# Attention scores of two heads in the two row halves of TensorE, the maximum's split on GpSimd, and the loop over heads written out

### What does this kernel compute?

```python
def _mha(x, wq, wk, wv, wo, bias):
    q = (x @ wq).reshape(b, s, H, dh)
    k = (x @ wk).reshape(b, s, H, dh)
    v = (x @ wv).reshape(b, s, H, dh)
    scores = jnp.einsum('bqhd,bkhd->bhqk', q, k) / np.sqrt(dh) + bias
    a = jax.nn.softmax(scores, axis=-1)
    o = jnp.einsum('bhqk,bkhd->bqhd', a, v).reshape(b, s, dm)
    return o @ wo
...
nx = _ln(x, ln1_g, ln1_b) * (1 + sc_m[:, None, :]) + sh_m[:, None, :]
o1 = _mha(nx, grid_wq, grid_wk, grid_wv, grid_wo, gb)   # gb = -|i - j|
o2 = _mha(nx, reg_wq, reg_wk, reg_wv, reg_wo, rb)       # |i - j| <= 1
o3 = _mha(nx, ent_wq, ent_wk, ent_wv, ent_wo, eb)       # i // 2 == j // 2
o4 = _mha(nx, sem_wq, sem_wk, sem_wv, sem_wo, sb)       # sb = 0
gate = softmax(concatenate([o1, o2, o3, o4], -1) @ fus_wg + fus_bg)
fused = (gate[..., 0:1] * o1 + ... + gate[..., 3:4] * o4) @ fus_wo
x = x + g_m[:, None, :] * fused
nx2 = _ln(x, ln2_g, ln2_b) * (1 + sc_f[:, None, :]) + sh_f[:, None, :]
x = x + g_f[:, None, :] * (silu(nx2 @ ffn_w1) * (nx2 @ ffn_w3) @ ffn_w2)
# then the second layer: linear attention, one context matrix per head
```

### What does the change do?

- The 48 + 12 + 3 rows of a head lie in one half of TensorE's 128 rows; two heads of a step share a column of `stk`, one in rows 0 to 62, one in rows 64 to 126. TensorE's queue puts an untransposed score of one half beside a transposed score of the other half. The diagonal part of the bias, one product of 128 rows before, is two of 64 rows (`f`).
- The split of the maximum moves from VectorE to GpSimd, and has four operations in place of five. The local attentions' work on GpSimd is cut into parts that follow the splits of steps 2 to 12.
- The 12 steps of the hardware loop are written out on every engine; `A_BUFS` goes from 2 to 3, and the product with v runs one key tile later.
- In the lead-in the scores of the first two steps come in pairs over four PSUM banks. Loads are reordered and cut, the second batch is normalised later, the last residual parts are made on GpSimd, and eight token products of half width become four of full width.
- The transposes of o (`o_back`) move from the first to the third key tile of a step, the transposes of the maximum from the second to the first.

The lines of the diff that carry this; the order changes of the first 30 us are told above and not shown.

```diff
+HALF = P // 2
+BIAS = 3 * QT
+MROW = DATA + BIAS
+PARTS = 3
+CROWS = HALF - DATA
...
-WARM = 20
-LOOPED = STEPS // 4 - 1
+WARM = 15
+WARM_S = 8
+A_BUFS = 3
 T_AT = (5, 7, 9, 11)
-O_AT = (6, 7)
+O_AT = (10, 11)
...
+        def ident_h(half, f):
+            return cb[HALF * half:HALF * (half + 1), P * (2 + f):P * (3 + f)]
+        def diag_h(half, f):
+            return cb[HALF * half:HALF * (half + 1), P * (4 + f):P * (5 + f)]
...
             def load(u, bg):
                 for side in range(2):
-                    src = qk_dram[u % 2][side].rearrange("n h d j q -> n (d j) h q")
-                    sp.dma_start(stk[0:DATA, u, side, :, :], src[bass.ds(bg, 1)].rearrange("o r h q -> (o r) h q")) \
-                        .then_inc(load_done[u], 16)
-                sp.dma_start(stk[MROW:ROWS, u, 1, :, :].rearrange("r h q -> r (h q)"), stk_o[:, G * S:2 * G * S]) \
-                    .then_inc(load_done[u], 16)
-            def max_rows(step, u):
+                    src = qk_dram[u % 2][side].rearrange("n (p s) d j q -> n s (d j) p q", s=2)
+                    for half in range(2):
+                        sp.dma_start(stk[HALF * half:HALF * half + DATA, u, side, :, :], src[bg, half]) \
+                            .then_inc(load_done[u], 16)
+            def max_rows(step):
+                u = step % 4
                 sp.wait_ge(sm["mt_evac"], step + 1)
-                sp.dma_start(stk[MROW:ROWS, u, 1, :, :],
-                             mrow[:, u % 2, :].unsqueeze(1).broadcast_to([3 * G, G, S])).then_inc(m_done[u], 16)
+                for h in HEADS:
+                    at = HALF * (h % 2) + MROW
+                    sp.dma_start(stk[at:at + PARTS, u, 1, h // 2, :],
+                                 mrow[PARTS * h:PARTS * (h + 1), u % 2, :]).then_inc(m_done[u][h // 2], 16)
...
+            for n in range(STEPS):
+                if n + 1 < STEPS:
+                    max_rows(n + 1)
+                if n + 4 < STEPS:
+                    sp.wait_ge(sm["a_free"], 2 + 4 * (n + 1))
+                    load(n % 4, (n + 4) // 2)
...
+            def split(step):
+                par = step % 2
+                m = mneg[:, par, :].rearrange("p (q h) -> p q h", h=G)
+                r = mres[:, par, :].rearrange("p (q h) -> p q h", h=G)
+                gp.wait_ge(sm["s_max"], 16 * (step + 1))
+                if step >= 2:
+                    gp.wait_ge(sm["mt_ready"], step - 1)
+                gp.tensor_copy(mprt[:, par, :, :, 0], m).then_inc(sm["split_step"], 1)
+                gp.wait_ge(sm["split_step"], 3 * step + 1)
+                gp.tensor_tensor(r, m, mprt[:, par, :, :, 0], ALU.subtract).then_inc(sm["split_step"], 1)
+                gp.wait_ge(sm["split_step"], 3 * step + 2)
+                gp.tensor_copy(mprt[:, par, :, :, 1], r).then_inc(sm["split_step"], 1)
+                gp.wait_ge(sm["split_step"], 3 * step + 3)
+                gp.tensor_tensor(mprt[:, par, :, :, 2], r, mprt[:, par, :, :, 1], ALU.subtract).then_inc(sm["m_split"], 1)
...
+            for n in range(4):
+                spread_v(n)
+            split(0)
+            split(1)
...
+            def local_part(n):
+                if n == 0:
+                    gp.wait_ge(sm["tok_act"], token_done(TOKENS))
+                    gp.wait_ge(sm["kv_moved"], 16 * 8)
+                    local_products(0, 3)
+                elif n == 1:
+                    local_products(3, 5)
+                    local_halve(0, 3, 4)
+                elif n == 2:
+                    local_halve(3, 5, 4)
+                    local_halve(0, 5, 2)
+                    link(gp.tensor_tensor(ls[:, :].unsqueeze(2), pg[:, :, 0:1], pg[:, :, 1:2], ALU.add))
+                    gp.tensor_tensor(lr, lr, lmask.unsqueeze(2).broadcast_to([P, 3 * NT, H]), ALU.add) \
+                        .then_inc(sm["loc_scores"], 1)
...
+            for n in range(STEPS - 2):
+                split(n + 2)
+                if n + 4 < STEPS:
+                    gp.wait_ge(sm["a_free"], 2 + 4 * (n + 1))
+                    spread_v(n + 4)
+                local_part(n)
...
+            def step(n):
+                for kt in range(QT):
+                    if 4 * n + kt >= A_BUFS:
+                        act.wait_ge(sm["a_free"], 4 * n + kt - A_BUFS + 3)
+                    for p in range(2):
+                        act.wait_ge(sm["st_ready"], 8 * n + 2 * kt + p + 1)
+                        act.activation(a_buf[:, (4 * n + kt) % A_BUFS, 2 * p:2 * p + 2, :], ps[:, 2 + 2 * p:4 + 2 * p, :],
+                                       ACT.Exp).then_inc(sm["st_free"], 1)
+                        if kt == 1 and p == 1:
+                            o_evac(n)
+                            if n + 1 < STEPS:
+                                max_evac(act, n + 1, (n + 1) % 2)
+                    if n == LOC_SOFT + 2 and kt == 0:
+                        act.wait_ge(sm["loc_soft"], 1)
+                        act.activation(ls[:, :], ls[:, :], ACT.Exp).then_inc(sm["loc_exp"], 1)
+                    if n == STEPS - 1 and kt == 3:
+                        gate_exp(0)
...
+            def row_max(step, r):
+                if r == 0 and step >= 2:
+                    dve.wait_ge(sm["m_split"], step - 1)
                 dve.wait_ge(sm["s_ready"], 16 * step + r + 1)
-                dve.tensor_reduce(mneg[:, par, r:r + 1], bank(r % 2), AX.X, ALU.max, negate=True) \
+                dve.tensor_reduce(mneg[:, step % 2, r:r + 1], bank(lead_bank(r) if step < 2 else r % 2), AX.X, ALU.max, negate=True) \
                     .then_inc(sm["s_max"], 1)
-            def split(step, par, k):
-                m = mneg[:, par, :].rearrange("p (h q) -> p q h", h=G)
-                r = mres[:, par, :].rearrange("p (h q) -> p q h", h=G)
-                if k == 0:
-                    dve.wait_ge(sm["s_max"], 16 * (step + 1))
-                else:
-                    dve.wait_ge(sm["split_step"], 4 * step + k)
-                if k == 0:
-                    dve.tensor_copy(mprt[:, par, :, 0, :], m).then_inc(sm["split_step"], 1)
-                elif k == 1:
-                    dve.tensor_tensor(r, m, mprt[:, par, :, 0, :], ALU.subtract).then_inc(sm["split_step"], 1)
-                elif k == 2:
-                    dve.tensor_copy(mprt[:, par, :, 1, :], r).then_inc(sm["split_step"], 1)
-                elif k == 3:
-                    dve.tensor_tensor(r, r, mprt[:, par, :, 1, :], ALU.subtract).then_inc(sm["split_step"], 1)
-                else:
-                    dve.tensor_copy(mprt[:, par, :, 2, :], r).then_inc(sm["m_split"], 1)
...
+            def step_max(n):
+                ahead = n + 2 < STEPS
+                for r in range(4 * G):
+                    if ahead:
+                        row_max(n + 2, r)
+                    if r == 10:
+                        o_inv(n)
+                    if r == 11:
+                        o_norm(n, (n + 1) % 2, (n + 1) // 2)
...
-            def score(u, r, step):
-                h, q = r // QT, r % QT
-                dst = bank(r % 2)
-                if step is not None:
+            def score(step, r):
+                u, half, q, pair = step % 4, r % 2, r // G, r % G // 2
+                at = HALF * half
+                dst = bank(lead_bank(r) if step < 2 else r % 2)
+                if step >= 2:
                     pe.wait_ge(sm["s_max"], 16 * step + r - 1)
-                ins = pe.matmul(dst, stk[:, u, 1, h, P * q:P * (q + 1)], stk[:, u, 0, h, :], start=True, stop=u % 2 == 1)
-                if u % 2 == 0:
-                    ins = pe.matmul(dst[:, P * q:P * (q + 1)], ident_b, diag_b, start=False, stop=True)
-                ins.then_inc(sm["s_ready"], 1)
-            def score_t(u, kt, h, step):
-                if h % 2 == 0:
-                    pe.wait_ge(sm["st_free"], 8 * step + 2 * kt + h // 2 + 1)
-                dst = bank(2 + h)
-                ins = pe.matmul(dst, stk[:, u, 0, h, P * kt:P * (kt + 1)], stk[:, u, 1, h, :], start=True, stop=u % 2 == 1)
-                if u % 2 == 0:
-                    ins = pe.matmul(dst[:, P * kt:P * (kt + 1)], ident_b, diag_b, start=False, stop=True)
-                if h % 2 == 1:
+                elif half == 0 and 16 * step + r >= 4:
+                    pe.wait_ge(sm["s_max"], 16 * step + r - 2)
+                ins = pe.matmul(dst, stk[at:at + MROW, u, 1, pair, P * q:P * (q + 1)], stk[at:at + MROW, u, 0, pair, :],
+                                start=True, stop=u % 2 == 1)
+                if u % 2 == 1:
+                    ins.then_inc(sm["s_ready"], 1)
+            def score_diag(step, r, f):
+                half, q = r % 2, r // G
+                if step % 2 == 0:
+                    ins = pe.matmul(bank(lead_bank(r) if step < 2 else r % 2)[:, P * q:P * (q + 1)],
+                                    ident_h(half, f), diag_h(half, f),
+                                    start=False, stop=f == 1)
+                    if f == 1:
```

(200 more changed lines are left out.)

396 lines of the change are left out of this document (153 added, 243 removed).

### Where does the old version spend its time?

One profiled execution on the slowest core, in us unless ns is written; L12 is line 12 of the kernel. 1 busy time (PEld: TensorE's weight loads), 2 busy tenths in 40 slices (PEclk: granted clock), 3 DMA queues, 4 the chain that ended last, 5 costly groups with the idle time before them and its releaser, 6 DMA issues.

```text
span 389.4 us, 7090 instructions
## 1 busy us (share of the span) xinstructions
PE 355.2 (91%) x2504; PEld 170.2 (44%) x2504; DVE 282.1 (72%) x627; ACT 191.0 (49%) x249; POOL 67.3 (17%) x67
## 2 busy tenths in 40 slices
PE   7966998949999999999999999997999989999795
PEld 3534664312243343343343343342224446667583
DVE  4673796897458888888878878889652167977884
ACT  1481356623337666666666656764335743123131
POOL 3300100894000000000000000179410001120301
PEclk9896999985569999999999999999558999999899
DMA  9798928020020221022022022110000000000001
GB/s 300 118 322 230 318 39 220 8 45 5 3 46 14 43 47 42 14 45 51 5 46 50 7 48 45 37 21 0 6 2 5 2 2 1 1 2 0 2 0 54
DMA packets 18088, 21.86 MB, mean 56 GB/s; under 512 B 1586, under 2 KB 16822, under 8 KB 17658
## 3 DMA queue, kind: packets, MB, share of 16 engines
q1 hardware_dynamic: 18068, 21.60, 22.8%
HBM read 11.89 MB, written 6.82 MB: 48 GB/s over the span
## 4 chain that ended last, share of the span: by engine, by line
PE 71%; DVE 16%; DMA 4%; ACT 3%; issue 3%; POOL 1%; SPq 0%; POOLq 0%; DVEq 0%; ACTq 0%
PE ps L1027 18%; PE ps L1003 18%; PE ps L1013 15%; DVE mneg L599 3%; PE ps L958 3%; PE ps L1037 2%; PE ps L1015 2%; DMA qk_gq<-parts 2%; PE ps L1005 2%; DVE mres L613 2%; PE ps L1159 2%; PE ps L1100 1%; DVE kv L541 1%; DMA x_sb<-x 1%; PE ps L1046 1%
## 5 line engine op out<-in xcount | busy, mean ns | idle before, releaser
L599 DVE TENSOR_REDUCE mneg<-ps 128x1 f32<-128x512 f32 x256 | 174.2, 687 | 62.1 <-PE ps L1005 32.3
L430 ACT ACTIVATE parts<-ps 128x1024 f32<-128x1024 f32 x128 | 130.9, 1024 | 105.7 <-PE ps L1015 53.8
L1003 PE MATMUL ps<-stk 76*128 76x512 bf16 x256 | 105.6, 413 | 18.4 <-DVE mneg L599 11.2
L1027 PE MATMUL ps<-parts,vb 128*32 128x256 f32 x1024 | 89.8, 421 | 1.5 <-ACT oev L421 1.0
L1013 PE MATMUL ps<-stk 76*128 76x512 bf16 x256 | 88.1, 412 | 0.8 <-issue 0.5
L1003 PEld LDWEIGHTS ps<-stk 76*128 76x128 bf16 x256 | 25.7, 100 | 86.0 <-DVE mneg L599 43.0
L1027 PEld LDWEIGHTS ps<-parts,vb 128*32 128x32 f32 x1024 | 22.2, 112 | 41.3 <-issue 37.6
L1013 PEld LDWEIGHTS ps<-stk 76*128 76x128 bf16 x256 | 25.4, 103 | 29.4 <-issue 9.6
L295 POOL COPY vb<-vc 128x128 f32 (+1 forms) x16 | 4.7, 303 | 182.7 <-PE ps L1027 156.3
L1015 PE MATMUL ps<-cb 128*128 128x128 bf16 x128 | 29.6, 232 | 0.0
L1005 PE MATMUL ps<-cb 128*128 128x128 bf16 x128 | 28.9, 226 | 0.0
(11 more groups left out here) (156 smaller groups left out, 384.6 us busy)
## 6 DMA issues: line engine op xcount, KB each, us to landing
kv<-kv SPq DMA_DIRECT2D x2, 896.0 KB
stk<-qk_gk SPq DMA_DIRECT2D x8, 192.0 KB
stk<-qk_gq SPq DMA_DIRECT2D x8, 192.0 KB
stk<-qk_sk SPq DMA_DIRECT2D x8, 192.0 KB
stk<-qk_sq SPq DMA_DIRECT2D x8, 192.0 KB
wc<-pk_c SPq DMA_DIRECT2D x1, 1024.0 KB, 18.1
qk_gk<-parts SPq DMA_DIRECT2D x2, 384.0 KB, 5.0
qk_gq<-parts SPq DMA_DIRECT2D x2, 384.0 KB, 5.6
```

Of the source, the lines that this page charges most:

```text
L430: act.activation(a_buf[:, kt % 2, 2 * p:2 * p + 2, :], ps[:, 2 + 2 * p:4 + 2 * p, :], ACT.Exp) \
L599: dve.tensor_reduce(mneg[:, par, r:r + 1], bank(r % 2), AX.X, ALU.max, negate=True) \
L1003: ins = pe.matmul(dst, stk[:, u, 1, h, P * q:P * (q + 1)], stk[:, u, 0, h, :], start=True, stop=u % 2 == 1)
L1027: ins = pe.matmul(bank(6)[VW * h:VW * (h + 1), q], vb[:, u, kt, h, :], a_buf[:, kt % 2, h, q], start=kt == 0 and half == 0, stop=kt == QT ...
```

### How long did it take before?

| what | value |
|---|---|
| time, median of 3 | 389.98 us |
| the profiled execution: time, span | 391.25 us, 389.4 us |
| busy share PE, PEld, DVE, ACT, POOL | 91%, 44%, 72%, 49%, 17% |
| mean granted TensorE clock | 0.91 of full speed |
| row maxima (L599), DVE | 256, mean 687 ns |
| Exp of two heads (L430), ACT | 128, mean 1024 ns |
| first score product, first Exp | 32.53 us, 62.79 us |
| the transposes of o (L1037) of step 14, and the last of them | 294.95 us, 307.75 us |

### What happened to the run time?

Run time went down by 16.5%.

The kernel after takes 326.12 us (median of 4 runs, 325.57 to 326.97), the kernel before in the same runs 390.81 us: ratio 0.8351, 95% interval 0.8303 to 0.84. That is 64.7 us less.

A forecast was written before the change was run, and what follows sets the result against it. The prediction took TensorE to bound the steady steps, with VectorE setting them after the change. Its sum was 390 - 32 (stalls) - 21 (14 shorter steps) - 5 (lead-in) = 332 us, range 319 to 353 us, 8 times in 10.

The forecast's parts named there:

- the steady step was bound by TensorE and would be bound by VectorE: Steps 3 to 12: TensorE busy 20.00 of 20 us at 14.04 us a step; VectorE's maxima then set 12.5 us, saving 21 us.
- TensorE alone would need 10.6 us: Steady steps: with the 32 scores of a step run as 16 pairs, TensorE needs about 10.6 us a step.
- row halves overlap: Score products on TensorE: two run in parallel in different row halves; if not, the step's saving falls away, about 353 us.
- this frees 3.4 us of TensorE a step: Steady steps: 16 pairs of scores, each saving 0.21 us, take 3.4 us of TensorE's time off a step.
- the two slow stretches: Steps 0 to 3 and 12 to 14: stalls and low clock cost 19.1 and 12.5 us extra; about 32 us taken off.
- the splits' move to GpSimd ends them: Steps beside GpSimd's local attentions: with the splits on GpSimd, VectorE has no such operation to stretch; about 32 us go.
- the clock follows a starved TensorE: Stalls beside the local attentions: TensorE starves during a 5.16 us split, and its clock stays at 0.50 afterwards though busy.
- The named way to a slower kernel: Steady steps: TensorE, no longer full, falls to 1.2 GHz, 10.6 us become 21; over eight steps 400 us; slower: chance 0.03.
- the lead-in gives 5 us: Start of the kernel, ahead of the steps: a shorter lead-in may give 5 us.

### Why was the prediction right, and which of its steps were not?

**The main cause.** Forecast were 332 us, with 319 to 353 as the range. The kernel got 64.7 us faster, 390.8 to 326.1 us, by two things of like size and a third. First, VectorE's short operations that split the maximum no longer meet GpSimd's long ones: the kernel before without GpSimd's local work took 360.3 us, 30.9 less. Second, two scores run in the two row halves of TensorE at once: the kernel after with every score over the full rows took 349.6 us, 23.5 more. Third, the first Exp starts 12.1 us earlier by the two traces. The sum, 66.5 us, is 1.8 above what was measured; the three come from different kernels, so it is a check of size and no proof that they add up. One new stall in step 9, 2.7 us, is part of the balance.

**That the steady step was bound by TensorE and would be bound by VectorE: right.** Forecast were 12.5 us a step in place of 14.04; it is 12.41. With the maxima taken over every second key the step falls to 11.19 us and the kernel to 308.0 us, so VectorE sets it. That TensorE alone would need 10.6 us was low: with VectorE out of the way a step still takes 11.2 us. It did not enter the sum, since VectorE's 12.4 us covers it.

**That row halves overlap: right; that this frees 3.4 us of TensorE a step: somewhat too much.** Two scores start at 156.93 us, both 0.39 us long. Over full rows the step is 14.23 us, although the loop is written out, the splits are on GpSimd and the product with v comes later; paired and with VectorE out of the way it is 11.19 us. The difference, 3.0 us, is an estimate from those two runs.

**That the two slow stretches were worth 32 us: right in size.** Steps 0 to 3 took 61.2 us and take 37.9 (58.17 to 96.06), steps 12 to 14 took 40.6 and take 24.2 (210.82 to 235.03). Over five steady steps of the same kernel that was 31.6 us too much, and is 0.1 now.

**That the splits' move to GpSimd ends them: not needed for it, and not shown to be enough.** With the four operations back on VectorE and the local work in parts no stall came: they took 0.17 to 0.21 us each, a step 13.17 us, the kernel 337.9 us. With the same splits on VectorE and the local work in two blocks they took up to 3.00 us, the clock fell to 0.57 in a 6 us window, and the kernel took 355.3 us. So it is enough to cut the local work into parts of about 8 us at most, which start about when the split of the step is over. The move of the splits is worth 11.7 us by another road: it takes 0.7 us a step off the engine that now sets the step. What was not tried is the splits on GpSimd with the local work in two blocks. There VectorE has no split that could be stretched, but the splits would stand in GpSimd's queue behind the blocks.

The two blocks brought back 17.4 us, not the 31 that the stretches cost the kernel before. In that run the clock was at 1.00 again from 100 us on, after split operations stretched until 92 us; in the kernel before it stayed at 0.50 for over 20 us. Why it came back sooner no run shows.

**What stretches a split: shown by which operations are stretched, and until when.** While GpSimd works, casts from SBUF to SBUF and subtractions with two SBUF inputs take up to 5.16 us, and maxima read from PSUM keep 0.68 us. Each stretched operation lasts until the GpSimd operation beside it ends. From the timeline of the kernel before:

```profile
81.17 5.60 POOL L311 TENSOR_TENSOR prod<-prod 128x2560 f32<-128x2560 f32 x1
81.64 5.16 DVE L613 TENSOR_TENSOR mres<-mneg,mprt 128x16 f32<-128x16 f32 x1
86.72 0.68 DVE L599 TENSOR_REDUCE mneg<-ps 128x1 f32<-128x512 f32 x1
86.84 2.32 POOL L312 TENSOR_TENSOR prod<-prod 128x1280 f32<-128x1280 f32 x1
87.32 1.87 DVE L615 CAST mprt<-mres 128x16 bf16<-128x16 f32 x1
```

The subtraction ends at 86.80 us and GpSimd's operation at 86.77; the cast ends at 89.19 and the next of GpSimd's at 89.16. The Trainium skill, "GPSIMD Engine Reference", Specifications, has it that GpSimd shares its SBUF interfaces with VectorE, with contention for instructions in a 2-port mode or with two SBUF inputs. By that rule the traces agree for the subtractions and the maxima; which mode the casts ran in no trace shows.

**That the clock follows a starved TensorE: right.** The kernel before, in windows (columns: stretch and length, busy us and instructions of PE, PEld, DVE, ACT and POOL, clock, DMA share, GB/s) and in the timeline:

```profile
84.00:88.00 4.00, 0.55 (x2) 0.33 (x3) 4.00 (x3) 0.00 (x0) 3.92 (x2) 0.51 0.00 0
92.00:112.00 20.00, 20.00 (x96) 5.88 (x97) 9.62 (x19) 7.82 (x9) 0.29 (x1) 0.50 0.13 26
```

```profile
82.66 0.66 PE L1037 MATMUL ps<-pa,oev 128*128 128x128 f32 x4
87.45 0.61 PE L1003 MATMUL ps<-stk 76*128 76x512 bf16 x1 [4.13 <-DVE mneg L599]
```

The clock fell to 0.51 where TensorE was busy 0.55 of 4 us, and was at 0.50 (1.2 GHz) from 92 to 112 us although TensorE was busy 20.00 of those 20 us; step 1 to step 2 took 30.3 us (82.66 to 112.93). Without the local work it was at 1.00 in the same places. The named way to a slower kernel, a TensorE that loses its clock because it waits for VectorE in every step, did not come: busy 19.03 of 20 us (96 to 116 us) it stayed at 1.00.

**That the lead-in gives 5 us: too small, it gave 12.1.** This is the term that was mis-sized: it alone is 7.1 us off, and the sum of 332 us was 5.9 above the measured time. The first score starts at 23.63 us in place of 32.53, 8.9 us earlier. Its loads of `stk` are issued from 18.19 us on in place of 27.93. Before them the parts of q and k have to be in DRAM: their writes are issued from 10.77 us on in place of 16.67, and the 384 KB write of q's parts lands in 3.0 us in place of 7.6. Before, 1.35 MB of `wc` (328 and 1024 KB) were issued ahead of these writes from the same engine, and the first step had a third load, the `stk_o` rows; TensorE waited 7.1 us until that one landed. After, that load is gone and `wc` is issued behind the first loads of `stk`. The paired scores and full-width token products make the stretch from first score to first Exp 27.1 us in place of 30.3, which is 3.2 us more. No run took these apart; they rest on the traces.

### What carries over to other kernels?

Before moving a short operation off an engine, look at what it overlaps in time: placing GpSimd's long SBUF work in windows where VectorE does only PSUM reads was worth more here than the move itself, 17 us (measured with the splits on VectorE) against 12. A stall of TensorE can cost a multiple of its length when the clock falls behind it: in step 1 of the kernel before it waited 5.1 us for VectorE (4.13 and 0.93), and the step took 16.2 us longer than a steady one. So the worth of removing one is read from step to step and not from the wait. When two products fit in the two row halves, check which engine sets the step next: here VectorE took over at 12.4 us, and 1.2 us of the gain on TensorE stayed out of reach.

### What did the runs show that was not expected?

A reciprocal of 256 elements takes 1.74 us on VectorE, in the kernel after at 167.4 us, against 0.25 us for one of 16 elements. It holds up the maxima, TensorE waits 1.8 us, the clock dips to 0.91 in the mean of 20 us, and two steps take 2.7 us longer. The kernel before had it in four pieces of 0.54 us.

In the kernel after, maxima and the normalisation of o beside GpSimd's operations of 0.8 to 3.5 us are no longer than alone (0.69 and 0.28 us). Both read at least one operand from PSUM. Reading SBUF alone does not stretch an operation, though: in the kernel before, a reciprocal of 64 elements from SBUF to SBUF takes 0.54 us at 262.25 us, while GpSimd works, and 0.54 us at 273.94 us, when GpSimd is idle.
